# Eight row statistics moved behind the router, attention's steps six and a half half slots apart

**Profiler page.** One profiled execution on the slowest core, in us unless ns is written; L12 is line 12 of the kernel. 1 busy time (PEld: TensorE's weight loads), 2 busy tenths in 40 slices (PEclk: granted clock), 3 DMA queues, 4 the chain that ended last, 5 costly groups with the idle time before them and its releaser, 6 DMA issues.

```text
span 1997.4 us, 39525 instructions; the slowest of 8 cores (1958.2 to 1997.4 us)
## 1 busy us (share of the span) xinstructions
PE 1898.3 (95%) x13691; PEld 1011.8 (51%) x13691; DVE 1132.4 (57%) x2014; ACT 932.3 (47%) x1712; POOL 486.8 (24%) x547
## 2 busy tenths in 40 slices
PE   5889988799999999999999999999999999999999
PEld 2445443345555555555555555555555555444444
DVE  4477777843465666656444565656566354456530
ACT  5457773323456565544445555556544344234200
POOL 1111121112332323233333233323233331111100
PEclk9999999899999999999999999999999999999999
DMA  6779777776545326346464542443364344767762
GB/s 197 242 236 297 249 266 239 222 264 224 163 118 174 96 82 188 96 140 204 133 211 154 164 158 91 128 138 107 107 216 146 104 138 143 241 237 246 234 209 85
DMA packets 179753, 353.85 MB, mean 177 GB/s; under 512 B 81611, under 2 KB 82275, under 8 KB 179558
## 3 DMA queue, kind: packets, MB, share of 16 engines
q1 hardware_dynamic: 111158, 232.16, 37.0%
q0 software_dynamic: 68400, 119.17, 18.1%
HBM read 389.40 MB, written 91.76 MB: 241 GB/s over the span
## 4 chain that ended last, share of the span: by engine, by line
PE 79%; DVE 8%; issue 5%; ACT 4%; DMA 3%; SPq 1%; DVEq 0%; ACTq 0%; POOL 0%; POOLq 0%
PE d L647 18%; PE d L648 18%; PE d L649 18%; PE pr L647 5%; PE pr L648 5%; PE pr L649 5%; PE po L647 2%; PE po L649 2%; PE po L648 2%; DMA ew<-xa_rows 1%; DVE bns L1157 1%; DVE wu L1149 1%; PE ps L863 1%; PE ps L848 1%; DVE pc L1234 1%
## 5 line engine op out<-in xcount | busy, mean ns | idle before, releaser
L1149 DVE TENSOR_TENSOR wu<-ew,wu 128x512 bf16<-128x512 f32 x624 | 393.7, 686 | 258.1 <-ACT wu L1393 239.3
L617 POOL DMA_INDIRECT ew<-wexp,widx x312 | 340.4, 1091 | 700.6 <-DVE wu L1149 634.4
L1393 ACT CAST wu<-ew 128x512 bf16<-128x512 f32 x624 | 344.3, 616 | 146.5 <-PE pr L649 98.4
L647 PE MATMUL d<-xb,wr 128*128 128x512 bf16 x1024 | 391.5, 382 | 15.8 <-DVE xo L954 6.9
L649 PE MATMUL d<-xb,wr 128*128 128x512 bf16 x1024 | 390.6, 381 | 1.1 <-issue 1.1
L648 PE MATMUL d<-xb,wr 128*128 128x512 bf16 x1024 | 391.1, 382 | 0.2 <-issue 0.2
L648 PE MATMUL pr<-rt,wu 128*128 128x128 bf16 x1248 | 214.5, 219 | 5.7 <-issue 5.7
L647 PE MATMUL pr<-rt,wu 128*128 128x128 bf16 x1248 | 214.4, 219 | 5.7 <-issue 3.1
L649 PE MATMUL pr<-rt,wu 128*128 128x128 bf16 x1248 | 214.5, 219 | 3.1 <-issue 3.0
L647 PE MATMUL d<-wr,xb 128*128 128x512 bf16 x512 | 197.0, 385 | 8.5 <-DVE wr L1143 4.9
L648 PE MATMUL d<-wr,xb 128*128 128x512 bf16 x512 | 197.3, 385 | 0.7 <-issue 0.7
(11 more groups left out here) (214 smaller groups left out, 2528.5 us busy)
## 6 DMA issues: line engine op xcount, KB each, us to landing
wr<-w_hl SPq DMA_DIRECT2D x192, 512.0 KB
ew<-wdense SPq DMA_DIRECT2D x64, 512.0 KB, 5.6
w_hl<-wr POOLq DMA_DIRECT2D x64, 512.0 KB, 6.9
y_d<-rt SPq DMA_DIRECT2D x78, 256.0 KB
ew<-xr_rows SPq DMA_DIRECT2D x20, 512.0 KB, 7.6
ew<-xa_rows SPq DMA_DIRECT2D x16, 512.0 KB, 7.0
xn_rows<-ew POOLq DMA_DIRECT2D x16, 512.0 KB, 5.6
v_tok<-xo SPq DMA_DIRECT2D x32, 256.0 KB
```

The source lines that it names most:

```text
L617: E.indirect_dma_start(out=(ed if down else eu)[i], out_offset=None, in_=wexp[down][i], in_offset=bass.IndirectOffsetOnAxis(ap=widx[:, q:q ...
L647: E.matmul(o, ah, bh, start=start, stop=False)
L1149: E.tensor_sub(lo, src, hi).then_inc(*v_ul.up(q, u))
L1393: E.copy(hi, src).then_inc(*a_u.up(q, u))
```

**Old kernel.**

| what | value |
|---|---|
| three timed runs | 2009.21, 2073.09, 2196.24 us, median 2073.09 |
| the profiled execution's own time | 1998.96 us |
| its span (slowest core; the cores lie from 1958.2 up) | 1997.4 us |
| TensorE matmuls busy | 1898.3 us, 95% |
| VectorE busy | 1132.4 us, 57% |
| ScalarE busy | 932.3 us, 47% |
| GpSimd busy | 486.8 us, 24% |
| chain that ended last | TensorE 79%, VectorE 8%, issue 5%, ScalarE 4%, DMA 3% |

**Computes.**

```python
xn = layernorm(x)                                   # x: (2, 8192, 1024) f32
# attention: softmax over the 16 heads of ONE token, not over tokens
q, k, v = split(xn @ w_qkv.T)                       # (b, n, 16, 64) each
attn = softmax(einsum("bnhd,bngd->bnhg", q, k) / 8, axis=-1)
o = swapaxes(einsum("bnhg,bngd->bnhd", attn, v), 1, 2).reshape(b, n, 1024)
att = o @ w_proj.T + b_proj
# router: sigmoid scores, best of 2 groups, 2 of 8 experts, weights scaled by 2.5
topk_idx, topk_w = route(xn2d, gate_weight, gate_bias)
routed = sum over the two experts e of topk_w * (relu(xn @ up[e].T) ** 2 @ down[e].T)
shared = relu(xn @ shared_up.T) ** 2 @ shared_down.T      # 1024 -> 2048 -> 1024
out = x + att + routed + shared
```

**Modification.** It moves stages to other half slots and changes two waits on TensorE that go with it. The transposes RX and RY and the gate G of each residual row come one half slot later. The statistics of group 1's rows start at half slot 83 and not 77, those of group 2 at 105 and not 85, those of group 3 at 113 and not 93, and the transposed statistics B1 follow their group's first row by 10 half slots and not 14. Group 1's normalization starts at 106 and not 96. The tables TO come at 102 and 107 and not 104 and 110, TI at 105 and 110 and not 108 and 112. Attention's eight steps of a group stand 6.5 half slots apart (rounded down) and not 6, so that the last ends three later. B1 of group 2 now stands behind TI and waits until the table is read, and TI waits for B1 of group 1 alone, as both use the PSUM bank `po`.

```diff
@@ stages()
-        put(h + 3, "RX", t)
-        put(h + 4, "RY", t)
-        put(h + 5, "G", t)
-    for c, first in ((1, 77), (2, 85), (3, 93)):
+        put(h + 4, "RX", t)
+        put(h + 5, "RY", t)
+        put(h + 6, "G", t)
+    for c, first in ((1, 83), (2, 105), (3, 113)):
         for t in range(4):
             put(first + 2 * t, "R", "a", 4 * c + t)
-        put(first + 14, "B1", "a", c)
+        put(first + 10, "B1", "a", c)
     for c in range(1, 4):
-        r = 128 * (c - 1) + 96
+
+        r = 128 * (c - 1) + (106 if c == 1 else 96)
         put(r - 4, "B2", "a", c)
...
-        put(104 + 6 * i, "TO", i)
-        put(108 + 4 * i, "TI", i)
+        put(102 + 5 * i, "TO", i)
+        put(105 + 5 * i, "TI", i)
...
-            put(b + 49 + 6 * (k - 2) + 5, "VL", c, k)
+            put(b + 49 + 13 * (k - 2) // 2 + 5, "VL", c, k)
         for k in range(8):
-            s = b + 49 + 6 * k
+            s = b + 49 + 13 * k // 2
             put(s, "S", c, k)
@@ tensor_prog, stage()
                     if s == b_jobs[0]:
                         E.wait_ge(*v_xt.at(15))
+                    elif s == b_jobs[1]:
+                        E.wait_ge(*v_tid.at())
                     else:
...
                     E.wait_ge(*v_oh.at(s[1]))
-                    E.wait_ge(*a_b.at("a", 3))
+                    E.wait_ge(*a_b.at("a", 1))
```

**Predicted.** TensorE, 95% busy, was taken to bound the kernel; 14 us of idle time, some 4 us of clock and perhaps 4 us from transposes gave 22 us off 1999, so 1977, stated as 1981 for timed runs, range 1962 to 2065.

**Effect.** The edit cost 0.91% of the run time.

The kernel became slower by 0.9%: a ratio of 1.0091 with a 95% interval of 1.0058 to 1.0123. Each kernel ran 18 times (medians 2017.83 us after and 2006.66 us before), and the ratios of this document compare only the executions in which neither die lay in a second, slower state. The profiled execution took 2018.95 us, its slowest core 2017.4 us; the medians of the four cores' spans of each die are 1981.3 and 2002.7 us, against 1970.5 and 1983.7 us before. On the less disturbed die the change so costs 10.8 us, on the other 19.0 us.

What follows compares the result with a forecast made beforehand.

Steps and rivals of the forecast that it cites:

- VectorE's list of work is what runs late: 300 to 400 us, group 0: TensorE idles 8.9 and 10.9 us while VectorE is busy 38.6 and 42.4 of 50 us.
- 18 were expected from 300 to 400 us: Of 19.7 us of TensorE idle time there, 14 us were to go, and some 4 us of clock to come back.
- one of the three waits: TensorE's longest waits, 7.0, 5.1 and 3.8 us, read as for VectorE's output sum, a row's cast, and P's low half.
- the 20 us go into the idle VectorE time behind 400 us: Eight row statistics, about 12 us with aggregation, and some 8 us of normalization move to where VectorE has 25.6 us to spare.
- The strongest way to the other side: Crowded half slots 102 to 121 delay expert work at 126 and attention's last step: 2060 us; slower by over 2%, 0.05.
- the wider attention steps in groups 1 to 3 change almost nothing: Attention's wider step spacing in groups 1 to 3 was expected to change almost nothing.
- the later transposes of the residual rows give back 4 us of 8.5 idle from 200 to 300 us: Transposes one half slot later were to give back perhaps 4 of TensorE's 8.5 us idle from 200 to 300 us.
- The sum: Whole kernel: 22 us of gain, 1.1% of the profiled 1999 us, so 1977; said as 1981 for the timed runs.

**Why the prediction was wrong.**

The forecast was a gain of 1.1%; the kernel became 0.9% slower (1.0058 to 1.0123). The main cause: two costs that its sum held to be nothing, some 11 us for attention's wider spacing in group 0 and 12 to 13 us for a token gather that is issued too late, together with 7 us given back between half slots 104 and 126, outweigh a gain that did come. With only those two costs taken away (attention's steps at 6 half slots again, the token gather issued ahead of the weight gathers), the undisturbed die took 1955.4 us against 1966.1 us for the kernel before. Some of that gain may be the token gather's order by itself, which was not tried on the kernel before: its half slots 126 to 138 took 46.7 us, and 43.9 us in the kernel with both costs taken away. The undisturbed die is, in each execution, the one whose four cores have the lower median span, and a half slot is a stretch of 12 dense matmuls of TensorE, by which all other work is placed.

- The step that VectorE's list of work is what runs late, and that the eight row statistics should leave it, was right in the main. With these rows moved alone, half slots 80 to 104 fell from 93.8 to 80.7 us. With all of the change except the spacing they took 77.5 us, a gain of 16 us where 18 were expected from 300 to 400 us; with the spacing too it is 9.9 us. VectorE's busy time from 300 to 400 us fell from 81.0 to 70.4 us, by half of the 20 us in the forecast. And one of the three waits was misread: the 5.1 us on ScalarE are not for a row's cast, but for the copy of a residual row's transposes out of PSUM, which the next transposes wait for. With the rows moved alone it stayed at 4.9 us.
- The step that the 20 us go into the idle VectorE time behind 400 us, at no cost, failed. VectorE did have 25.6 of 50 us free from 400 to 450 us, but a share of idle time says nothing of deadlines. Each row also needs a load, for which VectorE waited 11.1 us in all from 395 to 460 us, and a share of every engine's ordered list. Half slots 104 to 126 grew from 62.2 to 69.3 us. More important, the first gather of expert weights, which had been issued 11.1 us ahead of TensorE's half slot 126, now came 1.9 us ahead of it. The gather of the first expert tile's tokens is issued 10.2 us behind it and takes 17.0 us to be used, so TensorE waited 12.3 us, with a granted clock of 0.86 from 450 to 500 us. With the token gather issued ahead of the weights that wait vanished and half slots 126 to 138 went from 57.4 to 43.9 us. The Trainium skill, "DMA: Bandwidth & Descriptors", section "Two DMAs through the same engine are not ordered", says that within one queue of one DMA engine descriptors start in order, but are pipelined. The runs agree: behind eight others of 512 KB each the token gather took 17.0 us to be used, and issued ahead of them it was no longer waited for. When each gather landed was not read out.
- The strongest way to the other side was that the crowded half slots 102 to 121 delay the expert work at 126 and attention's last step, for 2060 us. For the expert work that is what came, at 12 to 13 us. For attention's last step the cause was another: it stands at half slot 99, ahead of the crowd, and it came late with the wider spacing alone, when nothing had been moved into half slots 102 to 121. The two costs were 23 to 25 us together, so 2060 was far too high; the 5% were for a loss of over 2%, which did not come, and a small loss had no price of its own.
- That the wider attention steps in groups 1 to 3 change almost nothing is true as it stands: on the undisturbed die, spacing 6 in group 0 alone and spacing 6 everywhere take 1467.0 and 1467.6 us from half slot 138 to the end. What failed is that group 0 was left out of the sum. There the spacing moves the last low half of attention's output from half slot 96 to 99 while the projection reads it at 101. In the kernel before, 6.5 alone made the undisturbed die 8 to 10 us slower: TensorE waited 8.1 us for that low half, a wait of 7.0 us at the output sum went away, and in all half slots 48 to 104 took 7.9 us more; on one core 2.4 us of that were idle time and 4.6 us busy time at a lower granted clock (0.90 and not 0.94 from half slot 80 to 104). In the changed kernel, 6 took half slots 48 to 104 from 198.5 to 187.8 us. On core 5, where it gave 12.2 us, the wait for the low half was 2.5 us of that, waits for ScalarE's copies of the transposes 3.1 us, and less busy time 5.0 us, at granted clocks of 1.00 and 0.96 and not 0.96 and 0.94. Why the clock and ScalarE's copies follow the spacing was not tested.
- That the later transposes of the residual rows give back 4 us of 8.5 idle from 200 to 300 us missed: TensorE's idle time there was 8.5 us before and 10.0 us after. No run moves them alone. From half slot 48 to 104 on core 5, TensorE's waits for ScalarE's copies of these transposes were 12.4 us before, 12.4 us with the eight rows moved alone, 8.8 us in the changed kernel and 5.7 us with spacing 6 again. So the later transposes seem to pay, and the wider spacing to take part of it back; that group 1's rows moved by six half slots as well leaves the split open.
- The sum was 22 us of gain. Up to half slot 138 it is a loss of 10.4 us in the profiled executions: -9.9 from 80 to 104, +2.5, +7.1 and +10.7 elsewhere. That is about what the undisturbed die lost, 10.8 us. The timed runs, which go by the slowest core, say some 18 us, and the other die of the profiled executions lost 19.0 us. There what lies behind half slot 138 differs between cores of one die by more than 10 us within one run, so the remaining some 8 us stay open. How the 7 us from 104 to 126 split is half open too: the rows moved alone account for 4.1 of them, the later normalization was not tried by itself.

**What to carry to other kernels.**

Before moving work into a stretch where an engine is idle, look for the next thing behind it that has a deadline and count its lead: here 9 of 11 us of lead were eaten, and the stretch had looked free. Among transfers that are issued together, put first the one that is needed first. The distance between a step and its reader is slack even when no wait shows: three half slots less of it, and TensorE waited 8.1 us where it had not waited. And a new wait is not its own price: compare the idle and the busy time of the whole stretch, as here 7.0 us of another wait went away and the granted clock fell.

**What the runs showed of the hardware.**

Moving one 0.95 us issue ahead of eight others, in the same half slot and with the weight gathers as late as before, saved 13.5 us of TensorE's time. The granted clock adds to such a wait: the stretch of 450 to 500 us that holds the 12.3 us of idling shows 0.86, where in the kernel before, idle for 0.8 us in it, it shows 1.00. And cores that run the same list differ by die: with spacing 6 everywhere, half slots 256 to 384 took 564.2 to 564.8 us on three cores of one die and 572.5 to 579.9 us on three of the other, in one execution.
